# Expert weights read in place through a register, instead of through a ring of copies

## What was changed

The ring buffers keep only biases, 34 KB a step: the columns of `b1` and the rows of `b2`. TensorE loads the number of the expert from `expert_i` into a register ahead of each first and each second product, and reads the weights in `wall` at an address that depends on it: as the stationary operand in the first product, as the moving one in the second. ScalarE now waits for the ring's DMA ahead of the GELU, and TensorE waits for it ahead of the second product instead of the first.

```diff
-        wbuf32 = late(WBUFS * W_ALL // 2, "p (b c) -> p b c", b=WBUFS)
+        wbuf32 = late(WBUFS * (W_ALL - W_B1) // 2, "p (b c) -> p b c", b=WBUFS)
...
-        b1_now = wbuf32[:, :, W_B1 // 2:W_B2 // 2]
+        b1_now = wbuf32[:, :, 0:FC]
...
-                    sp.dma_start(wbuf32[:, s % WBUFS, :], wall_words[:, bass.ds(e, 1), :].rearrange("p a c -> p (a c)")).then_inc(wb_in[s % WBUFS], 16)
+                    sp.dma_start(wbuf32[:, s % WBUFS, :], wall_words[:, bass.ds(e, 1), W_B1 // 2:W_ALL // 2].rearrange("p a c -> p (a c)")).then_inc(wb_in[s % WBUFS], 16)
...
                     reach(act, hl_done, g - 1)
+                    reach(act, wb_in[g % WBUFS], 16 * (g // WBUFS + 1))
...
-                    wts1 = wbuf[:, g % WBUFS, 0:2 * F].rearrange("p (m f) -> p m f", m=2)
-                    reach(pe, wb_in[g % WBUFS], 16 * (g // WBUFS + 1))
+                    e = pe.value_load(expert_i[0:1, g:g + 1], min_val=0, max_val=NE - 1)
+                    wts1 = wall[:, bass.ds(e, 1), 0:2 * F].rearrange("p a (m f) -> p m (a f)", m=2)
...
-                    wts2 = wbuf[:, z % WBUFS, 2 * F:4 * F].rearrange("p (m c d) -> p m c d", m=2, c=FC)
+                    e = pe.value_load(expert_i[0:1, z:z + 1], min_val=0, max_val=NE - 1)
+                    wts2 = wall[:, bass.ds(e, 1), 2 * F:4 * F].rearrange("p a (m c d) -> p m c (a d)", m=2, c=FC)
+                    reach(pe, wb_in[z % WBUFS], 16 * (z // WBUFS + 1))
...
-                        nc.tensor.matmul(o, ones2[:, :], wbuf[:, z % WBUFS, W_B2:W_ALL], start=True, stop=False)
+                        nc.tensor.matmul(o, ones2[:, :], wbuf[:, z % WBUFS, W_B2 - W_B1:W_ALL - W_B1], start=True, stop=False)
```

## What the kernel has to compute

```python
def _L0_ffn_ref(x, gate_w, w1, b1, w2, b2):
    xf = x.reshape(-1, d)                       # 8192 x 128
    logits = xf @ gate_w
    top_w, top_idx = jax.lax.top_k(logits, 2)
    top_w = softmax(top_w)
    combine = zeros((t, 8)).at[arange(t)[:, None], top_idx].add(top_w)
    h = gelu(einsum('td,edf->tef', xf, w1) + b1, approximate=False)
    y = einsum('tef,efd->ted', h, w2) + b2      # w1: 8 x 128 x 512, w2: 8 x 512 x 128
    return einsum('ted,te->td', y, combine)
x = _layernorm(x + attention(x))
x = _layernorm(x + _L0_ffn_ref(x, ...))
```

## The kernel as it stood

| | before |
|---|---|
| median of three runs | 731.04 us |
| the profiled execution | 729.39 us, span 727.6 us |
| TensorE matmuls busy | 617.2 us (85%), 10260 instructions |
| VectorE, ScalarE, GpSimd busy | 67%, 55%, 56% |
| expert weights into the ring, `area<-wall` | 71 DMAs of 546.0 KB, 3.7 us from issue to landing |
| token rows into SBUF, `E<-xs` | 71 DMAs of 132.0 KB, 3.4 us |
| second product, L1095, matmuls | 1704, 219 ns each |
| first product, L1081 from `xh`, matmuls | 568, 277 ns each |

### Its profile

How to read it: one execution, slowest core, us unless ns; L and a number is a source line. 1 busy time by engine, 2 the same in 40 slices (tenths; PEclk the granted TensorE clock), 3 DMA queues, 4 the chain that set the end, 5 groups by cost and what they waited for, 6 DMA issues and landing times.

```text
span 727.6 us, 26472 instructions
## 1 busy us (share of the span) xinstructions
PE 617.2 (85%) x10260; PEld 437.2 (60%) x10323; DVE 488.4 (67%) x1474; ACT 397.6 (55%) x884; POOL 404.5 (56%) x412
## 2 busy tenths in 40 slices
PE   3889978989898898899888129999999999993985
PEld 1456645655565565565555018888888888882331
DVE  4255674666756657766778827888888888883575
ACT  1356535645565554555454016777777776772465
POOL 6106657753545345457445723666666666685564
PEclk9999979999999999999999558999999999997899
DMA  2274202331333312332311156777787777763585
GB/s 77 78 235 139 76 23 73 94 104 43 91 95 98 93 50 90 86 111 70 91 52 36 49 162 235 265 257 264 267 271 265 266 265 255 267 229 121 157 259 166
DMA packets 84131, 107.74 MB, mean 148 GB/s; under 512 B 12434, under 2 KB 62613, under 8 KB 84007
## 3 DMA queue, kind: packets, MB, share of 16 engines
q1 hardware_dynamic: 75366, 88.98, 37.8%
q0 software_dynamic: 8640, 17.06, 7.7%
HBM read 31.27 MB, written 23.37 MB: 75 GB/s over the span
## 4 chain that ended last, share of the span: by engine, by line
PE 44%; DVE 17%; issue 12%; ACT 11%; SPq 6%; DMA 6%; POOL 3%; ACTq 0%; POOLq 0%
PE pT L992 8%; ACT area L643 6%; PE pS L982 6%; PE pO L1095 5%; DVE area L890 5%; PE pO L1010 4%; PE pC L954 4%; PE pS L998 3%; POOL zs L542 3%; DVE area L888 3%; DMA area<-zs 2%; PE pC L939 2%; SPq L377 2%; PE pC L942 2%; DMA Q<-q_nat 2%
## 5 line engine op out<-in xcount | busy, mean ns | idle before, releaser
L542 POOL DMA_INDIRECT zs<-E,dst x142 | 150.8, 1062 | 88.9 <-DVE dst L895 62.9
L515 POOL DMA_INDIRECT xs<-Y,pos x128 | 125.1, 977 | 109.3 <-PE pS L982 54.4
L601 ACT COPY PT<-pT 128x512 f32<-128x512 f32 x128 | 75.0, 586 | 128.8 <-PE pT L992 123.1
L1095 PE MATMUL pO<-area 128*128 128x128 f16 x1704 | 111.0, 219 | 0.0
L1095 PEld LDWEIGHTS pO<-area 128*128 128x128 f16 x1704 | 101.6, 98 | 0.1
L711 DVE TENSOR_REDUCE nmax<-pS 128x8 bf16<-128x512 f32 x128 | 88.1, 689 | 12.9 <-PE pS L982 12.0
L890 DVE SCALAR_TENSOR_TENSOR area<-area 128x1024 f16<-128x1024 f32 x71 | 87.0, 1225 | 2.4
L992 PE MATMUL pT<-ident,E 128*128 128x128 f32 x512 | 88.6, 299 | 0.0
L607 ACT ACTIVATE E<-pS 128x512 f32<-128x512 f32 x128 | 76.3, 598 | 4.2 <-PE pS L998 3.3
L1010 PEld LDWEIGHTS pO<-VB,PT 128*32 128x32 f32 x4096 | 45.3, 113 | 48.4 <-issue 47.1
L992 PEld LDWEIGHTS pT<-ident,E 128*128 128x128 f32 x512 | 56.6, 146 | 28.7 <-issue 28.2
(11 more groups left out here) (165 smaller groups left out, 1156.6 us busy)
## 6 DMA issues: line engine op xcount, KB each, us to landing
area<-wall SPq DMA_DIRECT2D x71, 546.0 KB, 3.7
E<-xs SPq DMA_DIRECT2D x71, 132.0 KB, 3.4
area<-zs SPq DMA_DIRECT2D x16, 512.0 KB, 4.7
area<-k_nat SPq DMA_DIRECT2D x192, 32.0 KB
Q<-q_nat SPq DMA_DIRECT2D x48, 128.0 KB
xT<-xT_in_dram SPq DMA_DIRECT2D x16, 256.0 KB
Y<-x SPq DMA_DIRECT2D x16, 256.0 KB
wall<-w SPq DMA_DIRECT2D x8, 512.0 KB, 7.6
```

Source lines behind the costliest of these rows:

```text
L515: nc.gpsimd.indirect_dma_start(xs, bass.IndirectOffsetOnAxis(ap=pos[:, c, t:t + 1], axis=0), Y[:, t, 0:ROW], None).then_inc(rows_out[t % B ...
L542: nc.gpsimd.indirect_dma_start(zs, bass.IndirectOffsetOnAxis(ap=dst[:, u, n:n + 1], axis=0), zrow[:, v, n, :], None, bounds_check=TOPK * T ...
L601: nc.scalar.copy(PT[:, t % 2, a, :, :].rearrange("p j q -> p (j q)"), pT[:, a, :]).then_inc(probsT_done, 1)
L1095: last = nc.tensor.matmul(o, hp[:, u, c, n * P:(n + 1) * P], wts2[:, part, c, :], start=False, stop=(c == FC - 1 and part == 0 and hp is Hl))
```

## A guess before measuring

It took a full PE to bound the expert stage at 3.11 us a step; 3.11 + 1.4 + 1.8 = 6.3 us, 3.2 us more, over 71 steps some 225 us. It predicted 930 us, range 810 to 1080.

## Timing with the edit

The edit cost 7.9% of the run time.

The changed kernel takes 785.69 us (median of ten runs, 781.73 to 794.18) against 727.94 us for the kernel before in the same comparison: a ratio of 1.0794, interval 1.074 to 1.0849. That is 57.75 us more, or 57.75 / 71 = 0.81 us for each expert step. The forecast had the direction, but its 930 us and its range from 810 us up were too high.

A forecast was written before the change was run, and what follows sets the result against it.

The forecast's parts named there:

- That the copies gain nothing: Expert stage: removing 71 copies of 546 KB inside SBUF gains about 0, since nothing on the chain waits for them.
- That the register work lies on TensorE's path and makes the kernel slower: Expert steps: register loads and address work add to PE in its own order, 3.2 us more a step; slower 0.93.
- The loads at 0.7 us each, 1.4 to 1.5 us a step: Two register loads a step on PE, priced by SyncE's issue intervals of 0.72 and 0.77 us.
- The 36 products at 0.05 us each, 1.8 us: Both products of a step: guessed extra for register arithmetic and slower decoding on each product with weights.
- the slower decoding of products: PE's 36 products a step: decoding slows, priced together with register arithmetic at a guessed 0.05 us each.
- All of it on the path because PE is full: Expert stage: PE busy 183.84 of 186.00 us, so the two loads' 1.4 to 1.5 us lengthen each step in full.
- the forecast's own counter-case: PE's sequencer runs ahead of the array, loads and arithmetic hide behind queued products; step stays 3.11 us, giving 730 us.
- That TensorE may lose clock: Expert stage: a PE idling between products may drop below clock 1.00, lengthening the step further; no size given.

## Review

### Why the prediction had the direction and missed the size

**The main cause.** The kernel became slower by 0.81 us a step, 57.75 us in all, because the change put 22 register instructions a step into TensorE's stream, and these took more time there than the stream had to spare. They are two loads of the expert's number with a register operation and a check each, and 16 address operations. With both products at a fixed address, and so without any of the 22, the kernel took 731.21 us against 785.69 us. With the second load left out it took 746.84 us, with seven of the 16 address operations left out 739.08 us. With all 22 kept but the second product's addresses spread over twice as many matmuls, or its load moved to another place, it still took 782.58 and 784.09 us. Removing instructions helped; moving them in these two ways did not. The traces fit this: without the 22 instructions TensorE's sequencer stood waiting at semaphores for 1.8 us a step beyond the shortest wait of 51 ns, with 11 of them for 0.4 us, and in the changed kernel no wait was longer than 51 ns. And ahead of the second product TensorE was idle for 0.26 to 0.29 us, though VectorE's result lay ready and the profile shows nothing else that it waited for.

**That the copies gain nothing: right.** The forecast put no DMA on the path. With the ring's weights gone and no register in their place, the kernel took 1.0051 times the time of before, no gain at all, although the DMA share of the stage fell from 0.79 to 0.35. Where the last half per cent comes from is open.

**That the register work lies on TensorE's path and makes the kernel slower: right.** In the changed kernel VectorE's result lies ready 1.2 us before the second product that uses it, against 0.05 us before the change. That the chain of waits is TensorE alone shows less, as it is so without any register too, where that result comes about 0.1 us ahead; the runs with instructions removed show it.

**The loads at 0.7 us each, 1.4 to 1.5 us a step: near enough.** The price was the interval between two DMA issues of SyncE. By its records a load on TensorE took 0.31 to 0.36 us and what belongs to it 0.151 and 0.018 us, about 0.5 us. In the stream of the changed kernel more time passed: 0.8 us (median) from the start of a load to the first address behind it. With one load of two left out 0.55 us a step came back. The price of 0.7 us lies between 0.55 and 0.8 us.

**The 36 products at 0.05 us each, 1.8 us: the count was wrong, and the sum not far off by luck.** The forecast counted one address for each matmul. The trace has eight for the twelve matmuls of the first product and eight for the 24 of the second (568 each over 71 steps), as many as the product has distinct slices of the weights, and one (71) where all 24 read the same slice. That is 16 operations for 36 matmuls, 46 ns each by their records, 0.74 us. Dropping seven gave 0.66 us a step, at least 0.094 us each, so one cost more than its own record; for 16 that would be 1.5 us, an estimate. A count too high and a guess too low nearly cancelled. The 0.05 us had no row behind it, and no run shows the slower decoding of products that it was to cover as well. The sum of all terms, 225 us more than before, stands for some 956 us; the forecast of 930 us was set below it without a term for the difference.

**"All of it on the path because PE is full": this is the step that failed.** Before the change the array was full (busy for 183.84 of 186.00 us of the expert stage), and the forecast took that for a full stream: it put the stream's room at nothing and added the whole register work to the step. The stream had room, 1.8 us a step by the waits of the kernel without registers, and ran ahead of the array. So the work of the 22 instructions, some 1.8 + 0.8 = 2.6 us of stream time (an estimate: the room that they used up and the loss; 1.74 us by their records), came through with only 0.81 us. The first product's load and its eight addresses alone took the kernel from 731.21 to only 734.36 us, with TensorE busy for 182.86 of the 186.00 us: there they hid behind the array's work. So far the forecast's own counter-case, that loads and arithmetic hide behind queued products, was true; it failed only when the second product's load and addresses used up the room, and from there an instruction cost more than its record (seven addresses 0.66 us a step, against 7 x 0.046 = 0.32 us).

How far the sequencer ran ahead shows in the same pass of the changed kernel: while the second product's load ran, from 521.6 us, the array worked off the first product's matmuls, which stand ahead of the load in the stream, until 522.13 us. But the cover was limited: the second product's first matmul, which uses no register, began only at 522.42 us, after the load's check at 522.2 us. What held it until then was not tried apart.

**That TensorE may lose clock: it did not happen.** The granted clock was 1.00 in the stage before and after, though TensorE was idle for about a quarter of a microsecond in each step. A lower clock stands in the trace of the kernel before where TensorE had far less to do: 0.51 from 400 to 440 us, with TensorE busy for 8.13 of the 40 us.

### What to carry to other kernels

TensorE had two budgets in this kernel, the array's time and the stream of its instructions; the page that showed the array full didn't say how full the stream was. Count the register instructions that a run-time address adds to one pass (here two loads with what belongs to them, and one operation for each distinct slice) and compare their time with the room of the stream; here the cost, 0.81 us a step, was neither nothing nor the whole sum. The sum of their records was too low as a measure of that time: 1.74 us, for some 2.6 us of stream time (the estimate above) against a room of 1.8 us. That room was read from a run, the kernel without registers; in the trace of the kernel before, every one of these semaphore waits took 51 ns and it did not show. Where the stream has no room left, try first to remove instructions: one load less gave 39 us here, another place for it gave nothing measurable.

### What the runs showed of the hardware that was not expected

The costs did not add up: with one of two loads left out 38.9 us came back, with seven of 16 addresses left out 46.6 us, together more than the 57.75 us that were lost. After either one only 15.6 or 7.9 us were left over the 731.21 us of the kernel without registers. A read-out of the chain piece by piece (0.2 to 0.3 us for the load, 0.43 us for the addresses) had each of them too small, because the idle time did not stand at the instructions that caused it: ahead of the second product it was 12.6 us in all from 454 to 640 us (47 gaps) in the changed kernel, and 0.5 us (2 gaps) when only the seven addresses, which stand behind that place in each pass, were left out.

Between the records of a load, its register operation and its check lie pauses, mostly of 0.06 to 0.12 us, that no record explains, and an address operation cost at least twice its 46 ns (0.094 us each where seven were left out): in the changed kernel two addresses start 0.12 us apart (median), with one or two matmuls between them, and in the second product with its halves interleaved 0.13 us, with two or four. Whether these are the reading of instructions or their execution was not tried.
